# Local attention: where the second chunk's inverse roots, its key scalings and the first maxima stand in the order of work

## The chip, the cores and the metric

The kernel runs on one core of one Trainium2 chip. The metric is the device time of one execution in microseconds (us). The core's engines work side by side and meet through semaphores: TensorE (PE; its weight loads are shown as PEld), VectorE (DVE), ScalarE (ACT), GpSimd (POOL), and SyncE (SP), which issues the transfers of the main loop. PSUM is used as eight banks of 128 x 512 float32.

## The reference, cut to what matters

Four batches of 1024 tokens of width 128 go through two branches that are added to the input. The second branch has two layers, and the change lies in their local attention:

```
q, k, v = split(shift_token(x) @ wqkv, 3)        # 8 heads of width 64
q = l2norm(q) * qs;  k = l2norm(k) * ksc
q, k = rotary_xpos(q, k)
sim = einsum(q * 8, k of this window of 64 and of the one before)
sim = where(i < j or i > j + 64 or no key, -max, sim)
o = softmax(sim) @ v
x = x + o @ wo                                    # then a gated two-layer product
```

`l2norm` divides each head's vector by its length. The kernel rotates first and divides later: keys are multiplied by the inverse length, and queries get theirs as the scale of the softmax's exponential.

## The kernel before, in words

The loop over the batches (L452) runs four times. In each batch the first branch is worked off, and then the two layers `l` of the second. A layer works on two chunks of 512 tokens. For each chunk eight products give the keys (k = 0 to 3) and queries (k = 4 to 7); ACT copies and squares them, DVE multiplies them by the rotation tables (L1130, L1134) and adds (`rotated`, L1109). For the lengths, PE sums the squares (`sum_squares`, L771), ACT copies the sums (`copy_sums`, L1034), and PE transposes them (`turn_sums`, L779) into bank 4 for the first chunk and bank 5 for the second. DVE's `norms` (L1265) makes the inverse roots of these: eleven small instructions of `inv_root` (L308 to L313), and four that split the keys' part into three bfloat16 parts (L1274 to L1277). PE transposes that (`turn_norms`, L787), ACT copies it to `rT` (`copy_norms`, L922), and for each of the four key tiles PE spreads it over a bank (`spread_norms`, L797) and DVE multiplies the keys by it in place (`scale`, L1284).

Attention runs over eight tiles `t` of 128 tokens, two windows each; heads are worked in two groups `g` of four. The steps of a tile, with the names of the code:

- `window_scores` (PE, L639 a mask of two products, L647 32 products) into banks 0 and 1 for even tiles, 2 and 3 for odd ones; tile t from 2 on waits until the exponentials of tile t-2 have read their banks (`win_exp`);
- `window_maxima` (DVE, L1177 and L1179);
- `window_probs` (ACT, L930 four exponentials with their sums for group 0, L936 four for group 1; from tile 2 on it also waits until tile t-2's probabilities are transposed);
- `window_scale` (DVE: L1193, L1195 scale group 0; L1199, L1200 sum group 1 and invert). POOL (L512) scales group 1 with that;
- `window_turn` (PE, L661, four transposes into bank 4 and four into bank 5), copied by DVE (`window_lay`, L1186) and ACT (L946);
- `window_weigh` (PE, L677) into bank 7, copied by ACT (`window_out`, L952).

Tiles 0 to 3 need only the keys and queries of the first chunk; tile 4 is the first that reads keys of the second.

Each engine has one list of instructions, written by hand, and takes it in order; nothing but the order of the calls in the source and the semaphore waits sets when a step runs. Around the change the order is, on DVE:

```
scale(0, 2)
rotated(l, 1, B_QK - 1)
scale(0, 3)
norms(1)
window_maxima(l, 0)
window_maxima(l, 1)
for k in range(4):
    scale(1, k)
window_attention(l)
```

On PE it is the scores of tiles 0 and 1, then `turn_norms(1)` and the four `spread_norms(1, k)`, then `window_attention`, which for each t gives the scores of t+1, the weighing of t-2 and the transposes of t-1. ACT copies the norms first of all in its `window_attention` (L956). These lists run eight times, once in each layer of each batch. Below, "first layer" is l = 0 and "second layer" is l = 1; times are of the fourth batch.

## Time and profile before

| | |
|---|---|
| median of 3 runs | 1246.46 us (1242.74 to 1247.6) |
| the profiled execution, its own time | 1245.12 us |
| its span, first to last instruction | 1243.5 us |
| busy: PE, DVE, ACT, POOL | 83%, 70%, 60%, 8% of the span |
| mean granted TensorE clock | 0.941 |

Busy shares are averages over stages with different limits. A timeline row gives the start of a group of like instructions, how long it lasted, engine, line, what it writes and reads, how many there were, and in brackets the engine's idle time just before it with what ended that. The granted clock is 1.00 where TensorE has its full 2.4 GHz and 0.50 where it has 1.2 GHz.

### The profile page before, as it was taken

To read this page: it belongs to the slowest core of one execution; us is meant where nothing else is said; L and a number is where in the kernel's file an instruction comes from. 1 tells how busy PE (TensorE), PEld (TensorE's weight loads), DVE (VectorE), ACT (ScalarE), POOL (GpSimd) and SP (SyncE) were. 2 spreads that over 40 slices of the span, in tenths; PEclk is the share of its full clock that TensorE was granted. 3 is DMA by queue.
4 is the path that set the end of the run, shared out by engine and by line. 5 is a ranking of instruction groups with operands and counts; after the bars stand their busy time and mean duration, and the time that the engine had idled before them with its cause. 6 is when DMAs were issued, how large, how long until landed. Compare 5 with 4: busy or idle time off the path is not lost. (4 is left out here: it accounts for less than half of the span.)

```text
span 1243.5 us, 24701 instructions
## 1 busy us (share of the span) xinstructions
PE 1034.9 (83%) x9422; PEld 548.2 (44%) x9422; DVE 872.5 (70%) x1922; ACT 752.2 (60%) x1680; POOL 105.0 (8%) x100
## 2 busy tenths in 40 slices
PE   3988899789698889969968889987986888998797
PEld 3642553264364264326436336433634633632452
DVE  5749965984385995698447598478745779759863
ACT  0458675586256686559527659565843675855673
POOL 1100110020110020002030002000203000200110
PEclk9989899989799899999989989998997998999899
DMA  7003301410001310240010140033001024002300
GB/s 283 19 7 122 74 1 53 122 27 18 28 10 53 118 32 1 85 114 3 17 36 3 68 131 2 1 110 90 10 9 37 2 94 106 2 8 109 84 19 17
DMA packets 39200, 66.11 MB, mean 53 GB/s; under 512 B 5408, under 2 KB 19360, under 8 KB 37152
## 3 DMA queue, kind: packets, MB, share of 16 engines
q1 hardware_dynamic: 37920, 62.29, 16.2%
q10 hardware_dynamic: 1152, 2.10, 0.5%
q8 instruction: 82, 1.34, 0.5%
q14 instruction: 46, 0.38, 0.1%
HBM read 12.99 MB, written 2.10 MB: 12 GB/s over the span
## 5 line engine op out<-in xcount | busy, mean ns | idle before, releaser
L512 POOL TENSOR_TENSOR prob<-prob,recb 128x512 f32<-128x512 f32 x64 | 66.5, 1040 | 904.7 <-DVE recb L1200 904.7
L522 PE MATMUL bank<-hTz,wb_s 128*128 128x512 f32 x256 | 130.8, 624 | 0.1
L930 ACT ACTIVATE prob<-bank,negb,inv_norm 128x128 f32<-128x128 f32 x256 | 120.7, 575 | 0.1
L1044 ACT ACTIVATE raw<-bank,vec_s 128x512 f32<-128x512 f32 x128 | 89.1, 696 | 45.1 <-PE bank L522 25.1
L936 ACT ACTIVATE prob<-bank,negb,inv_norm 128x128 f32<-128x128 f32 x256 | 104.4, 595 | 0.0
L1130 DVE TENSOR_TENSOR pc<-raw,tab_s 128x512 f32<-128x512 f32 x128 | 87.6, 684 | 17.4 <-ACT raw L1044 17.3
L522 PE MATMUL bank<-hTz,w_s 128*128 128x512 f32 (+1 forms) x192 | 87.8, 602 | 12.2 <-DVE hTz L1225 12.2
L1134 DVE TENSOR_TENSOR ps_<-rot,tab_s 128x512 f32<-128x512 f32 x128 | 87.7, 685 | 10.9 <-DMA rot<-raw 10.4
L1109 DVE TENSOR_TENSOR qk<-pc,ps_ 128x512 f32<-128x512 f32 x128 | 87.6, 684 | 0.0
L1177 DVE TENSOR_REDUCE negb<-bank 128x8 f32<-128x1024 f32 x64 | 78.1, 1221 | 12.5 <-PE bank L647 12.0
L661 PE MATMUL bank<-ident_s,prob 128*128 128x128 f32 x512 | 79.1, 296 | 6.7 <-POOL prob L512 6.4
L522 PEld LDWEIGHTS bank<-hTz,wb_s 128*128 128x128 f32 x256 | 49.0, 198 | 72.0 <-issue 67.2
L930 ACT ACTIVATION_READ_ACCUMULATOR prob<-bank,negb,inv_norm 128x1 f32 x256 | 80.0, 324 | 0.0
L1048 ACT ACTIVATE sq<-bank 128x512 f32<-128x512 f32 x128 | 76.8, 600 | 4.9 <-PE bank L771 4.9
L647 PE MATMUL bank<-qk 64*64 64x128 f32 (+1 forms) x2048 | 79.3, 293 | 0.0
L1092 ACT ACTIVATE vS<-bank,bias 128x512 f32<-128x512 f32 (+1 forms) x48 | 32.9, 685 | 75.3 <-PE bank L522 75.3
L1332 DVE SCALAR_TENSOR_TENSOR oT<-bank,bias,vS 128x512 f32<-128x512 f32 (+1 forms) x48 | 36.0, 749 | 58.6 <-ACT vS L1092 58.6
L647 PEld LDWEIGHTS bank<-qk 64*64 64x64 f32 x2048 | 62.0, 145 | 31.2 <-issue 31.2
L522 PE MATMUL bank<-wb_s,hTz 128*128 128x512 f32 x128 | 75.5, 674 | 0.0
L677 PE MATMUL bank<-probT,vS 128*64 128x64 f32 x1024 | 66.3, 228 | 5.9 <-issue 5.9
L661 PEld LDWEIGHTS bank<-ident_s,prob 128*128 128x128 f32 x512 | 58.8, 149 | 17.7 <-POOL prob L512 11.2
L677 PEld LDWEIGHTS bank<-probT,vS 128*64 128x64 f32 x1024 | 52.6, 137 | 26.6 <-issue 20.5
(165 smaller groups left out, 2015.2 us busy)
## 6 DMA issues: line engine op xcount, KB each, us to landing
rot<-raw SPq DMA_DIRECT2D x256, 128.0 KB, 2.0
vS<-vB SPq DMA_DIRECT2D x24, 512.0 KB, 5.3
vS<-vB SPq DMA_DIRECT2D x8, 384.0 KB, 7.3
xn_tok<-x SPq DMA_DIRECT2D x5, 512.0 KB, 3.6
tab_s<-tabs SPq DMA_DIRECT2D x1, 2048.0 KB, 20.9
vS<-x SPq DMA_DIRECT2D x4, 512.0 KB, 3.7
out<-vS SPq DMA_DIRECT2D x8, 256.0 KB, 2.4
wb_s<-wb SPq DMA_DIRECT2D x1, 1536.0 KB, 16.7
```

Of the source, the lines that this page charges most:

```text
L522: mm = pe.matmul(bank[0:m, i % RING, 0:n], lhs, rhs, start=(q == 0), stop=(q == len(parts) - 1))
L647: mm = pe.matmul(dst[64 * half:64 * half + 64, g, (h + 1) * P - w:(h + 1) * P], qk[r, h, q0:q0 + 64], qk[r, 4 + h, q0 + 64 - w:q0 + 64], s ...
L661: mm = pe.transpose(turn_bank[g][:, h * P:(h + 1) * P], prob[:, t % 2, g, h, :], ident_s[:, :])
L677: mm = pe.matmul(head_bank[1][64 * g:64 * g + 64, h * P + 64 * half:h * P + 64 * half + 64], v, probT[:, t % 2, g, h, 64 * half:64 * half ...
L930: ins = act.activation(prob[:, t % 2, 0, h, :], s_bank[t % 2][:, 0, h * P:(h + 1) * P], ACT.Exp, bias=negb[:, t % 2, 0, h:h + 1], scale=qu ...
L936: ins = act.activation(prob[:, t % 2, 1, h, :], s_bank[t % 2][:, 1, h * P:(h + 1) * P], ACT.Exp, bias=negb[:, t % 2, 1, h:h + 1], scale=qu ...
L1044: act.activation(raw[:, jb % 4, :], bank[:, i % RING, :], ACT.Identity, scale=vec_s[:, g:g + 1]).then_inc(raw_rdy, 1)
L1048: act.activation(sq[:, jb % 4, :], bank[:, i % RING, :], ACT.Square)\
L1109: dve.tensor_tensor(qk[:, qk_tile(k), cc(c)], pc[:, j % 2, :], ps_[:, j % 2, :], ALU.add).then_inc(sum_rdy, 1)
L1130: dve.tensor_tensor(pc[:, j % 2, :], raw[:, jb % 4, :], ct, ALU.mult)
L1134: dve.tensor_tensor(ps_[:, j % 2, :], rot[:, jb % 4, :], st, ALU.mult).then_inc(prod_rdy, 1)
L1177: link(dve.tensor_reduce(b_, s_bank[t % 2].rearrange("p g (h k) -> p g h k", h=4), AX_X, ALU.max, negate=True))
```

## The change

On DVE the maxima of tiles 0 and 1 now stand ahead of the second chunk's inverse roots, and the maxima of tile 2 right behind these, ahead of `window_scale` of tile 0. The four scalings of the second chunk's keys, which stood in one piece, are put between the steps of tiles 1 and 2. `scale(0, 3)` changes places with the last `rotated`. On PE `turn_norms(1)` and the spreading follow with them into `window_attention`, and the scores of tile 0 no longer wait for the last `rotated`. On ACT `copy_norms(l, 1)` moves behind the exponentials of tile 1. As bank 4 and bank 5 hold tile 0's transposes by then, the second chunk's norms are spread over banks 6 and 7. Nothing is added to or taken from what is computed.

```diff
+        def side_bank(c, k):
+            return 4 + 2 * (k % 2) if c == 0 else 7 if k == 1 else 6
...
 # PE, window_scores
                             pe.wait_ge(side_free, side_n(l, 0, 3) + 1)
-                            pe.wait_ge(sum_rdy, pair(l, 1, B_QK - 1) + 1)
...
 # PE, window_turn
-                            if t == 0:
-                                pe.wait_ge(side_free, side_n(l, 1, 3) + 1)
...
 # PE, spread_norms(l, c, k)
+                        if c and k in (0, 3):
+                            pe.wait_ge(side_free, n)
+                        elif k >= 2:
+                            pe.wait_ge(side_free, n - 1)
+                        pe.matmul(bank[:, side_bank(c, k), :], ...
...
 # PE, window_attention
                             if 1 < t + 1 < TILES:
                                 window_scores(l, t + 1)
+                            if t == 1:
+                                turn_norms(l, 1)
+                                spread_norms(l, 1, 0)
+                                spread_norms(l, 1, 1)
+                            if t == 2:
+                                spread_norms(l, 1, 2)
                             if t >= 2:
                                 window_weigh(l, t - 2)
                             if t >= 1:
                                 window_turn(l, t - 1)
+                            if t == 2:
+                                spread_norms(l, 1, 3)
...
                         window_scores(l, 1)
-                        turn_norms(1)
-                        for k in range(4):
-                            spread_norms(1, k)
                         window_attention(l)
...
 # ACT, window_attention
-                        copy_norms(l, 1)
                         for t in range(TILES):
                             window_probs(l, t)
+                            if t == 1:
+                                copy_norms(l, 1)
...
 # DVE, window_attention
+                        window_maxima(l, 2)
                         for t in range(TILES):
-                            if 1 < t + 1 < TILES:
+                            if 2 < t + 1 < TILES:
                                 window_maxima(l, t + 1)
+                            if t in (1, 2):
+                                scale(1, 2 * t - 2)
                             if t >= 1:
                                 window_lay(l, t - 1)
+                            if t in (1, 2):
+                                scale(1, 2 * t - 1)
                             window_scale(l, t)
...
                         scale(0, 2)
+                        scale(0, 3)
                         rotated(l, 1, B_QK - 1)
-                        scale(0, 3)
-                        norms(1)
                         window_maxima(l, 0)
                         window_maxima(l, 1)
-                        for k in range(4):
-                            scale(1, k)
-                        window_attention(l)
+                        norms(1)
+                        window_attention(l, scale)
```

DVE, before, from the end of `norms(1)` (rsp) over the maxima of tiles 0 and 1 (negb), the four scalings (qk), `window_scale` of tile 0 (recb to recb) to the maxima of tile 2:

```order
L1276 CAST rsp<-nw 128x4x8
L1277 TENSOR_TENSOR rsp<-nw,rsp 128x4x8
L1177 TENSOR_REDUCE negb<-bank 128x8
L1179 TENSOR_TENSOR negb<-negb,inv_norm 128x8
L1177 TENSOR_REDUCE negb<-bank 128x8
L1179 TENSOR_TENSOR negb<-negb,inv_norm 128x8
L1284 TENSOR_TENSOR qk<-bank,qk 128x512 x4
L1193 RECIPROCAL recb<-sumb 128x4
L1195 TENSOR_TENSOR prob<-prob,recb 128x512
L1199 TENSOR_REDUCE sumb<-prob 128x4
L1200 RECIPROCAL recb<-sumb 128x4
L1177 TENSOR_REDUCE negb<-bank 128x8
```

The same place with the change, whose lines have other numbers (L1188 and L1190 are the maxima, L1300 a scaling, L1197 the copy of transposed probabilities), again from the end of `norms(1)`:

```order
L1293 TENSOR_TENSOR rsp<-nw,rsp 128x4x8
L1188 TENSOR_REDUCE negb<-bank 128x8
L1190 TENSOR_TENSOR negb<-negb,inv_norm 128x8
L1204 RECIPROCAL recb<-sumb 128x4
L1206 TENSOR_TENSOR prob<-prob,recb 128x512
L1210 TENSOR_REDUCE sumb<-prob 128x4
L1211 RECIPROCAL recb<-sumb 128x4
L1300 TENSOR_TENSOR qk<-bank,qk 128x512
L1197 COPY probT<-bank 128x512
L1300 TENSOR_TENSOR qk<-bank,qk 128x512
L1204 RECIPROCAL recb<-sumb 128x4
```

One maximum, that of tile 2, now stands between the inverse roots and `window_scale` of tile 0, where two maxima and four scalings stood; the maxima of tiles 0 and 1 come ahead of the roots, and the scalings one by one behind.

PE, with the change, from the scores of tile 1 on (L642 mask, L650 scores, L690 `turn_norms`, L702 spreading, L662 transposes of tile 0):

```order
L642 MATMUL bank<-cbf_s 128x512 x2
L650 MATMUL bank<-qk 64x128 x16
L642 MATMUL bank<-cbf_s 128x512 x2
L650 MATMUL bank<-qk 64x128 x16
L690 MATMUL bank<-cbf_s,rsp 24x128 x4
L702 MATMUL bank<-rT,cbf_s 128x512 x2
L662 MATMUL bank<-ident_s,prob 128x128 x8
L642 MATMUL bank<-cbf_s 128x512 x2
L650 MATMUL bank<-qk 64x128 x16
L702 MATMUL bank<-rT,cbf_s 128x512
```

Between the scores of tile 1 and those of tile 2 nothing stands any more; `turn_norms` and all four spreadings stood there before.

ACT, second layer, before, from the copy of the sums (L1034) over that of the norms (L922) to the exponentials of tile 0:

```order
L1034 ACTIVATE vS<-bank 128x512
L922 ACTIVATE rT<-bank 24x512
L930 ACT_TABLE_LOAD
L930 ACTIVATE prob,sumb<-bank,negb,inv_norm 128x128 x4
L936 ACTIVATE prob<-bank,negb,inv_norm 128x128 x4
```

The same place with the change, where L932 is the copy of the norms:

```order
L1045 ACTIVATE vS<-bank 128x512
L940 ACT_TABLE_LOAD
L940 ACTIVATE prob,sumb<-bank,negb,inv_norm 128x128 x4
L946 ACTIVATE prob<-bank,negb,inv_norm 128x128 x4
L940 ACTIVATE prob,sumb<-bank,negb,inv_norm 128x128 x4
L946 ACTIVATE prob<-bank,negb,inv_norm 128x128 x4
L932 ACTIVATE rT<-bank 24x512
```

The load of the exponential's table no longer stands behind the copy of the norms.

## Rows read from the trace of the kernel before

**Rows 1.** Windows: PE, PEld, DVE, ACT, POOL busy, clock, DMA; first layer, batches one, four.

```profile
128.73:144.73 16.00, 12.79 (x152) 7.72 (x156) 14.51 (x36) 8.84 (x32) 1.04 (x1) 0.74 0.38 88
...
1040.42:1056.42 16.00, 12.83 (x156) 7.94 (x156) 14.35 (x36) 8.85 (x32) 1.04 (x1) 0.75 0.39 91
```

**Rows 2.** Timeline of DVE, first layer.

```profile
1042.22 0.23 DVE L308 TENSOR_SCALAR nw<-bank 128x64 f32<-128x64 f32 x1 [0.81 <-PE bank L779]
...
1045.81 1.22 DVE L1177 TENSOR_REDUCE negb<-bank 128x8 f32<-128x1024 f32 x1
...
1047.15 1.22 DVE L1177 TENSOR_REDUCE negb<-bank 128x8 f32<-128x1024 f32 x1
...
1048.50 2.53 DVE L1284 TENSOR_TENSOR qk<-bank,qk 128x512 f32<-128x512 f32 x4
1050.94 0.17 DVE L1193 RECIPROCAL recb<-sumb 128x4 f32<-128x4 f32 x1
```

**Rows 3.** Timelines of PE and POOL, first layer.

```profile
1042.97 1.99 PE L647 MATMUL bank<-qk 64*64 64x64 f32 x32
...
1045.42 1.10 PE L647 MATMUL bank<-qk 64*64 64x128 f32 x32
...
1050.63 0.60 PE L639 MATMUL bank<-cbf_s 128*128 128x512 bf16 x2 [0.34 <-ACT prob L936]
...
1052.73 1.04 POOL L512 TENSOR_TENSOR prob<-prob,recb 128x512 f32<-128x512 f32 x1 [94.02 <-DVE recb L1200]
```

**Rows 4.** Timeline of ACT, first layer.

```profile
1046.89 0.59 ACT L922 ACTIVATE rT<-bank 24x512 bf16<-24x512 bf16 x1 [5.87 <-PE bank L787]
1047.38 0.43 ACT L930 ACTIVATE prob<-bank,negb,inv_norm 128x128 f32<-128x128 f32 x1
...
1050.48 0.43 ACT L930 ACTIVATE prob<-bank,negb,inv_norm 128x128 f32<-128x128 f32 x1
...
1054.97 0.60 ACT L946 ACTIVATE probT<-bank 128x512 f32<-128x512 f32 x1 [1.28 <-PE bank L661]
1055.46 0.45 ACT L930 ACTIVATE prob<-bank,negb,inv_norm 128x128 f32<-128x128 f32 x1
...
1059.52 0.52 ACT L930 ACTIVATE prob<-bank,negb,inv_norm 128x128 f32<-128x128 f32 x1
```

**Rows 5.** Timelines of ACT and DVE, second layer.

```profile
1162.84 1.28 ACT L930 ACT_TABLE_LOAD   x1
1164.14 0.46 ACT L930 ACTIVATE prob<-bank,negb,inv_norm 128x128 f32<-128x128 f32 x1
...
1170.47 1.22 DVE L1177 TENSOR_REDUCE negb<-bank 128x8 f32<-128x1024 f32 x1 [1.76 <-PE bank L647]
...
1172.34 0.45 ACT L930 ACTIVATE prob<-bank,negb,inv_norm 128x128 f32<-128x128 f32 x1
```

**Rows 6.** Timeline of PE, second layer.

```profile
1158.42 0.59 PE L639 MATMUL bank<-cbf_s 128*128 128x512 bf16 x2 [0.97 <-DVE qk L1284]
...
1160.51 1.10 PE L647 MATMUL bank<-qk 64*64 64x128 f32 x32
...
1167.45 1.03 PE L639 MATMUL bank<-cbf_s 128*128 128x512 bf16 x2 [1.09 <-ACT prob L936]
1168.42 1.99 PE L647 MATMUL bank<-qk 64*64 64x128 f32 x32
...
1175.29 0.66 PE L661 MATMUL bank<-ident_s,prob 128*128 128x128 f32 x4 [0.34 <-POOL prob L512]
```

**Rows 7.** Windows, columns as in rows 1: before, in and behind PE's pauses.

```profile
1046.90:1050.60 3.70, 1.34 (x4) 0.34 (x4) 3.63 (x8) 3.70 (x14) 0.00 (x0) 1.00 0.13 35
...
1052.60:1055.00 2.40, 2.32 (x13) 1.71 (x10) 2.23 (x6) 1.12 (x5) 1.04 (x1) 0.50 0.00 0
...
1162.20:1167.40 5.20, 1.76 (x5) 0.36 (x4) 4.93 (x10) 5.13 (x15) 0.00 (x0) 0.71 0.33 71
1167.40:1170.40 3.00, 2.95 (x35) 1.79 (x36) 1.27 (x3) 3.00 (x12) 1.04 (x1) 0.50 0.00 0
```

More of the change, by code:

```diff
@@ L670, in window_weigh @@
                         pe.wait_ge(v_shifted[t // TPC], 32 * (l + 1))
+                        if t == 0:
+                            pe.wait_ge(side_free, side_n(l, 1, 1) + 1)
                         if on(l, t):
@@ L681, in window_weigh, with turn_norms, spread_norms @@
                         mm.then_inc(win_heads, 1)
+                    def turn_norms(l, c):
+                        pe.wait_ge(rsp_rdy, l * CHUNKS + c + 1)
+                        for tt in range(TPC):
+                            mm = pe.transpose(bank[0:24, 6 + c, tt * 64:(tt + 1) * 64].bitcast(BF16),
+                                              rsp[:, c, tt, :], identb)
+                        mm.then_inc(rt_full, 1)
+                    def spread_norms(l, c, k):
+                        n = side_n(l, c, k)
+                        pe.wait_ge(rt_rdy, l * CHUNKS + c + 1)
+                        if c and k in (0, 3):
+                            pe.wait_ge(side_free, n)
+                        elif k >= 2:
+                            pe.wait_ge(side_free, n - 1)
+                        pe.matmul(bank[:, side_bank(c, k), :], seln[:, k * P:(k + 1) * P], rT[:, c, :], start=True,
+                                  stop=True).then_inc(side_full, 1)
                     def window_attention(l):
@@ L781, in turn_sums @@
                             mm.then_inc(sums_turned, 1)
-                        def turn_norms(c):
-                            pe.wait_ge(rsp_rdy, l * CHUNKS + c + 1)
-                            for tt in range(TPC):
-                                mm = pe.transpose(bank[0:24, 6 + c, tt * 64:(tt + 1) * 64].bitcast(BF16),
-                                                  rsp[:, c, tt, :], identb)
-                            mm.then_inc(rt_full, 1)
-                        def spread_norms(c, k):
-                            n = side_n(l, c, k)
-                            pe.wait_ge(rt_rdy, l * CHUNKS + c + 1)
-                            if c or k >= 2:
-                                pe.wait_ge(side_free, n - 1)
-                            pe.matmul(bank[:, 4 + 2 * (k % 2), :], seln[:, k * P:(k + 1) * P], rT[:, c, :], start=True,
-                                      stop=True).then_inc(side_full, 1)
                         def values(t):
@@ L822, in _ @@
                                 sum_squares(1, 0)
-                                turn_norms(0)
+                                turn_norms(l, 0)
                             if k >= 5:
-                                spread_norms(0, k - 5)
+                                spread_norms(l, 0, k - 5)
                             values(k)
-                        spread_norms(0, 3)
+                        spread_norms(l, 0, 3)
                         sum_squares(1, 1)
```

4 lines of the change are left out of this document (2 added, 2 removed).

## The prediction

> **What bounds the kernel now.** I read the page's part 1 and the chain that ended last first. No engine is at its limit over the whole span, and the chain passes from engine to engine, so the stage that is changed has to be read by itself. The second view is a table by stage (windows): of the 16 us that begin with the copy of the second chunk's sums in the first layer, DVE is busy 14.35 and ACT 8.85 [rows 1]; the first batch gives nearly the same figures, and I take the four batches as alike. Then come the timelines of the engines in that stretch. ACT stands idle 5.87 us until the norms are turned [rows 4], and its exponentials of tile 0 start at 1047.38. From tile 2 on ACT works without a pause: tile 2 starts at 1055.46 and tile 3 at 1059.52, 4.06 us per tile [rows 4]. So in a layer the end of attention is set by **when ACT comes to tile 2**, and whatever moves that moment moves all that follows; eight such moments (two layers, four batches) make the result.
>
> What decides that moment is not ACT's start. Tile 1's exponentials start at 1050.48, 3.10 behind tile 0's, so ACT is through with them near 1053.6; then it idles 1.28 until PE has tile 0's transposes [rows 4]. Those wait for POOL, which begins at 1052.73 [rows 3], 1.79 behind the first instruction of `window_scale` of tile 0 at 1050.94 [rows 2]. The chain is therefore DVE's list up to `window_scale` of tile 0, then POOL, transposes and ACT's copy, and DVE has no longer pause in it than the 0.81 ahead of the inverse roots [rows 2]. These stand where DVE would otherwise wait for the scores of tile 0: they run from 1042.22 to 1045.81, 3.59 us, while PE ends those scores at 1042.97 + 1.99 = 1044.96 [rows 2, 3].
>
> **The change, part by part.** DVE's work is the same; only its place differs. What is in front of `window_scale` of tile 0 loses four scalings (1048.50 to 1050.94, 2.44 us) and gains the maxima of tile 2 (1.34 us, the step from 1045.81 to 1047.15) [rows 2]. That alone would be 1.10 us earlier. Against it, the roots no longer fill the wait for the scores, and the maxima of tile 2 have a wait of their own: PE may not begin those scores before tile 0's exponentials have been read.
>
> First layer, in the times of the fourth batch. Maxima of tile 0 start at 1044.96 instead of 1045.81, so the exponentials, 1.57 behind, start at 1046.53 (0.85 earlier) and end 3.10 later at 1049.63. The scores of tile 1 end at 1045.42 + 1.10 = 1046.52 [rows 3]; maxima of tile 1 end at 1047.86 and the roots at 1051.45. The scores of tile 2 start 0.15 behind the exponentials, as before (1050.63 behind 1050.48) [rows 3, 4], at 1049.78. At TensorE's full clock a tile's scores take 1.60 (two tiles from 1158.42 to 1160.51 + 1.10), at half 2.96 (1167.45 to 1168.42 + 1.99) [rows 6]: they end at 1051.38 or 1052.74. The maxima of tile 2 therefore start at 1051.45 or 1052.74 and take 1.34; `window_scale` and POOL take 1.79 + 1.04 [rows 2, 3]; from POOL's end (1053.77) to ACT's copy it was 1.20 at half clock [rows 3, 4], and with four transposes in 0.66 [rows 6] I estimate 0.75 at full; the copy takes 0.49. Tile 2's exponentials start at 1056.86 with everything at full clock, 1057.31 with the transposes alone at half, 1058.60 with both at half: **1.40, 1.85 or 3.14 later** than 1055.46.
>
> Second layer. There the scores of tile 0 did wait for DVE (0.97) [rows 6]; the scaling that they wait for now stands one instruction of 0.61 earlier, so the scores of tiles 0 and 1 end at 1159.41 and 1161.00. The load of the exponential's table, 1.28 us behind the copied norms [rows 5], now falls into ACT's idle time. Exponentials of tile 0 start at 1160.98 instead of 1164.14, 3.16 earlier, and end at 1164.08; maxima of tile 1 end at 1162.34, roots at 1165.93; scores of tile 2 at 1165.83 or 1167.19; the maxima end at 1167.27 or 1168.53, POOL at 1170.10 or 1171.36. Tile 2's exponentials start at 1171.34 with all at full clock, 1172.60 with those scores alone at half, 1173.05 with both at half, against 1172.34 [rows 5]: **1.00 earlier, 0.26 later or 0.71 later**. The gain is small although ACT starts 3.16 earlier, because DVE's idle 1.76 ahead of tile 2's maxima [rows 5] lay off the chain before and lies on it now.
>
> Behind tile 2. PE comes to tile 3's scores only behind tile 0's transposes, and two scalings (0.61 each) stand among the steps of tile 2 on DVE. From tile 2's exponentials on: scores of tile 3 done after 1.1, then maxima 1.34, copy 0.6, two scalings, 1.79, POOL 1.04 and 0.75 for transposes make 7.85, while ACT needs 7.64 (4.06 + 3.10 + one copy): 0.2 lost, I take 0.3. Should those scores run at half clock, 1.36 more, so 1.6.
>
> Edits with one answer: the dropped waits cost and bring nothing in the first layer, where PE went from the transposed sums to the scores without a pause; the spreading waits for other banks, but for events that are over by then; the four spreadings (about 0.4 each) fill PE's pauses; POOL and the transfers have the same lists, and no DMA is moved or waits for a moved step, SP's queue included. If their cover went, the four spreadings would cost at most 1.5 us per stretch.
>
> **Which clock.** PE's pause grows. Between the scores of tile 1 and tile 2 it had the turned norms and four spreadings, 1.34 us busy of 3.70, and the granted clock fell from 1.00 to 0.50 behind that; in the second layer it was 1.76 of 5.20, and the scores of tile 2 ran at 0.50 [rows 7]. With the change nothing is left in that pause (3.1 us in both layers), and a second pause follows until the transposes. I take the first layer as now (transposes alone at half): 1.85 + 0.3 = 2.15. In the second layer the scores of tile 2 at half: 0.26, and behind it 0.95, midway between 0.3 and 1.6, as the second pause may bring a second fall: 1.2. Together 3.35 per batch, four times: **+13.4 us**. The profiled execution took 1245.12 us, 1.3 below the median of 1246.46; the forecast is 1258.5 us.
>
> The Trainium skill has a rule that speaks against this change ("TensorE: Matmul & The Clock Gate", section "Why this matters for your kernels"): leave no idle gaps between bursts of matmuls, or the clock drops back to half. By that rule, and the rows of the granted clock agree with it, the sum is nearer to +13 than to the +4 of a clock that holds.
>
> **Rivals.** (a) The clock holds at full behind the pauses: 1.40 + 0.3 - 1.00 + 0.3 = 1.0 per batch, +4 us, 1249 us. For it: in the first layer it was still 1.00 right up to the scores of tile 2 [rows 7]. Against it: it fell behind both pauses, and they had work in them. (b) Faster: ACT's earlier start is kept to the end, 0.85 + 3.16 = 4.0 per batch, -16 us, 1229 us. Its place is ACT's idle time between tiles 1 and 2; it holds if tile 0's transposes are ready when tile 1's exponentials end, near 1052.7 in the first layer, while DVE's list puts them at 1056.4 or later. Half of the gain would still be 1237. (c) The clock is at half in all the named steps: 3.14 + 1.6 + 0.71 + 1.6 = 7.05 per batch, +28 us, 1273 us. The orders of the two kernels show that the steps do move as described, so I leave no chance for a change without effect.
>
> **How the numbers follow.** Forecast 0.60, with its own range from 1253 to 1266 (the steps behind tile 2 at 0.3 or 1.6, the first layer's scores at either clock); (a) 0.22; (b) 0.09; (c) 0.09. The range of 1245 to 1268 leaves out (b) and (c). About 0.5%, 6.2 us, is what a measurement can tell from no change: below 1240.2 lies (b), 0.09; from there to 1252.7 lie (a) and the lowest of the forecast, 0.24; above, 0.67.
>
> **What would show it.** In the new profile ACT's exponentials of tile 0 should start, counted from the copy of the sums, some 0.9 us earlier in the first layer and 3.2 in the second; DVE should be idle some 3.5 us ahead of the maxima of tile 0 in the first layer and 1.3 in the second; ACT should idle over 3 us between tiles 1 and 2, ended by the transposes; and PE should stand still for some 3 us ahead of the scores of tile 2. An ACT without that pause would prove (b); a granted clock of 1.00 in the transposes and scores there, (a).

## The result

The changed kernel takes 1268.34 us (median of four runs, 1261.65 to 1274.84) against 1247.03 us for the kernel before (four runs, 1242.74 to 1250.55): the ratio is 1.0172, 95% interval 1.0108 to 1.0236. It is slower, as forecast, but by 21 us where 13.4 were predicted, and the time lies 0.3 us above the predicted range.

The profiled execution of the changed kernel took 1270.16 us, its span is 1268.5 us, 25.0 more than before. The page's first part shows the busy time of each engine, which hardly moved; the mean granted clock fell from 0.941 to 0.931.

```profile
PE 1036.3 (82%) x9350; PEld 557.5 (44%) x9422; DVE 873.9 (69%) x1922; ACT 755.9 (60%) x1680; POOL 104.8 (8%) x100
```

So nearly all of the 25 us are waiting. Where they arise is read from ACT's timeline, first layer of the fourth batch, which answers to [rows 4]: the copy of the sums, the first exponentials of tiles 0, 2, 3 and 4, and ACT's copies of the transposed probabilities of tiles 0 and 2 (L956).

```profile
1060.13 0.60 ACT L1045 ACTIVATE vS<-bank 128x512 f32<-128x512 f32 x1 [1.78 <-PE bank L801]
...
1064.84 0.46 ACT L940 ACTIVATE prob<-bank,negb,inv_norm 128x128 f32<-128x128 f32 x1 [4.11 <-DVE negb L1190]
...
1076.28 0.60 ACT L956 ACTIVATE probT<-bank 128x512 f32<-128x512 f32 x1 [4.30 <-PE bank L662]
1076.77 0.45 ACT L940 ACTIVATE prob<-bank,negb,inv_norm 128x128 f32<-128x128 f32 x1
...
1081.88 0.45 ACT L940 ACTIVATE prob<-bank,negb,inv_norm 128x128 f32<-128x128 f32 x1
...
1086.32 0.60 ACT L956 ACTIVATE probT<-bank 128x512 f32<-128x512 f32 x1 [0.42 <-PE bank L662]
1086.81 0.45 ACT L940 ACTIVATE prob<-bank,negb,inv_norm 128x128 f32<-128x128 f32 x1
```

Counted from the copy of the sums, tile 0's exponentials start at 4.71 instead of 6.96, and tile 2's at 16.64 instead of 15.04: ACT's earlier start is lost in an idle time of 4.30 us (1.28 before) that the transposes end. Then comes what the forecast did not have: tile 3 follows tile 2 after 5.11 us and tile 4 follows tile 3 after 4.93, where both steps were 4.06 before. From tile 4 on the step is 4.06 again.

PE and POOL in the same stretch (answers to [rows 3]; L642 mask, L650 scores, L662 transposes, L516 POOL):

```profile
1062.22 1.10 PE L650 MATMUL bank<-qk 64*64 64x64 f32 x32
...
1068.38 0.53 PE L642 MATMUL bank<-cbf_s 128*128 128x512 bf16 x1 [3.49 <-ACT prob L946]
1068.84 1.99 PE L650 MATMUL bank<-qk 64*64 64x128 f32 x32
...
1075.13 1.12 PE L662 MATMUL bank<-ident_s,prob 128*128 128x128 f32 x4 [0.82 <-POOL prob L516]
1076.04 1.06 PE L642 MATMUL bank<-cbf_s 128*128 128x512 bf16 x2
1077.03 1.91 PE L650 MATMUL bank<-qk 64*64 64x128 f32 x32
...
1082.76 0.38 PE L642 MATMUL bank<-cbf_s 128*128 128x512 bf16 x1 [1.09 <-DVE qk L1300]
...
1085.19 1.10 PE L662 MATMUL bank<-ident_s,prob 128*128 128x128 f32 x8
...
1074.03 1.04 POOL L516 TENSOR_TENSOR prob<-prob,recb 128x512 f32<-128x512 f32 x1 [94.58 <-DVE recb L1211]
...
1084.10 1.04 POOL L516 TENSOR_TENSOR prob<-prob,recb 128x512 f32<-128x512 f32 x1 [5.62 <-DVE recb L1211]
```

PE stands still for 3.49 us ahead of tile 2's scores. Those then take 1.99, and those of tile 3 1.91, where 1.10 is their time at full clock. Later PE waits 1.09 for a key scaling (L1300) ahead of tile 4's scores. DVE's timeline (answers to [rows 2]): maxima of tiles 0, 2 and 3 (L1188), `window_scale` of tile 0 and of tile 2 (L1204), and between the last two a scaling.

```profile
1063.37 1.23 DVE L1188 TENSOR_REDUCE negb<-bank 128x8 f32<-128x1024 f32 x1 [1.22 <-PE bank L650]
...
1070.89 1.23 DVE L1188 TENSOR_REDUCE negb<-bank 128x8 f32<-128x1024 f32 x1 [0.91 <-PE bank L650]
...
1072.24 0.17 DVE L1204 RECIPROCAL recb<-sumb 128x4 f32<-128x4 f32 x1
...
1079.01 1.23 DVE L1188 TENSOR_REDUCE negb<-bank 128x8 f32<-128x1024 f32 x1 [1.65 <-PE bank L650]
...
1081.71 0.69 DVE L1300 TENSOR_TENSOR qk<-bank,qk 128x512 f32<-128x512 f32 x1
1082.32 0.17 DVE L1204 RECIPROCAL recb<-sumb 128x4 f32<-128x4 f32 x1
```

The windows of the same stretch (answers to [rows 7]; the clock is the third number from the end) are: PE's pause, scores of tile 2 with turned norms, transposes of tile 0 with scores of tile 3, and what follows.

```profile
1064.90:1068.38 3.48, 0.00 (x0) 0.11 (x2) 3.10 (x11) 3.48 (x14) 0.00 (x0) 1.00 0.70 149
1068.38:1072.04 3.66, 2.98 (x38) 1.92 (x37) 2.54 (x8) 3.46 (x13) 0.00 (x0) 0.51 0.00 2
1073.20:1078.94 5.74, 4.92 (x43) 3.37 (x43) 4.05 (x9) 2.66 (x11) 2.08 (x2) 0.52 0.01 3
1078.94:1086.30 7.36, 6.25 (x115) 5.00 (x118) 6.66 (x12) 6.04 (x19) 1.04 (x1) 1.00 0.01 2
```

The half clock begins as PE resumes behind an empty pause and lasts until tile 3's scores are done. Read in the same way, the eight stretches (two layers, four batches) give two sums for each kernel: **T2**, the starts of tile 2's exponentials behind the copy of the sums (here 16.64), and **T24**, the time from there to tile 4's (here 10.04; a steady 8.12 each would make 65.0). They grew by 9.0 and 18.7 us, together 27.7; the rest of the program took 2.7 less. All the runs, with these sums from the profiled executions:

| kernel | median us | ratio, 95% interval | T2 | T24 |
|---|---|---|---|---|
| before | 1247.03 | | 125.3 | 65.1 |
| changed | 1268.34 | 1.0172 (1.0108 to 1.0236) | 134.3 | 83.8 |
| 1: maxima of tile 2 back | 1260.21 | 1.0129 (1.0101 to 1.0158) | 124.1 | 82.2 |
| 2: scalings moved only | 1274.06 | 1.0228 (1.0208 to 1.0249) | 140.4 | 75.7 |
| 3: no scalings | 1264.40 | 1.0155 (1.0111 to 1.0199) | 132.5 | 74.4 |
| 4: pauses filled | 1261.68 | 1.0132 (1.0092 to 1.0172) | 132.9 | 70.5 |
| 5: before, table early | 1243.62 | 0.9969 (0.9946 to 0.9991) | 122.2 | 65.3 |
| 6: before, two scalings later | 1247.69 | 0.9990 (0.9966 to 1.0013) | 125.0 | 65.4 |
| 7: 5 and 6 | 1245.70 | 0.9996 (0.9964 to 1.0028) | 120.8 | 65.9 |
| 8: 1 and 4 | 1261.41 | 1.0088 (1.0063 to 1.0113) | 131.1 | 71.3 |
| 9: 8, second filling moved | 1255.81 | 1.0064 (1.0037 to 1.0092) | 115.9 | 86.0 |
| 10: 9, scalings sooner | 1252.43 | 1.0021 (0.9990 to 1.0052) | 117.0 | 81.9 |
| 11: 3 and 4 | 1256.14 | 1.0060 (1.0022 to 1.0099) | 132.8 | 65.2 |
| 12: before, table early, pauses filled | 1238.27 | 0.9921 (0.9894 to 0.9948) | 121.6 | 65.0 |

T2 and T24 together give the start of tile 4; they have to be read together, as a later tile 2 can hide a limit that lies behind it. Executions of one kernel differ by 1 to 22 us, as the clock also varies in other parts of the batch (last section), so a profiled execution's T2 and T24 are compared, and for the whole the ratios, which go by executions of the kernel before taken alongside (medians 1245.99 to 1247.72) and leave out the three longest of experiment 10.

### The profile page after: what moved, and what is told of

Same layout as the page of the kernel before. It is cut to its first block and busy times, and to the rows that moved or that the text cites. A ratio compares the mean times of both kernels' runs of the same rounds, so it can differ in the third digit from the quotient of the medians.

```text
span 1268.5 us, 24609 instructions
## 1 busy us (share of the span) xinstructions
PE 1036.3 (82%) x9350; PEld 557.5 (44%) x9422; DVE 873.9 (69%) x1922; ACT 755.9 (60%) x1680; POOL 104.8 (8%) x100
## 5 line engine op out<-in xcount | busy, mean ns | idle before, releaser
L516 POOL TENSOR_TENSOR prob<-prob,recb 128x512 f32<-128x512 f32 x64 | 66.5, 1039 | 930.1 <-DVE recb L1211 930.1
L940 ACT ACTIVATE prob<-bank,negb,inv_norm 128x128 f32<-128x128 f32 x256 | 117.0, 515 | 30.4 <-DVE negb L1190 30.4
L1188 DVE TENSOR_REDUCE negb<-bank 128x8 f32<-128x1024 f32 x64 | 78.3, 1223 | 38.2 <-PE bank L650 37.7
L946 ACT ACTIVATE prob<-bank,negb,inv_norm 128x128 f32<-128x128 f32 x256 | 100.7, 537 | 0.0
L662 PE MATMUL bank<-ident_s,prob 128*128 128x128 f32 x512 | 82.2, 301 | 12.3 <-POOL prob L516 11.7
L650 PE MATMUL bank<-qk 64*64 64x128 f32 (+1 forms) x2048 | 85.0, 309 | 0.0
L650 PEld LDWEIGHTS bank<-qk 64*64 64x64 f32 x2048 | 66.8, 154 | 33.0 <-issue 33.0
L526 PEld LDWEIGHTS bank<-hTz,wb_s 128*128 128x128 f32 x256 | 48.7, 196 | 71.3 <-issue 66.4
L956 ACT ACTIVATE probT<-bank 128x512 f32<-128x512 f32 x64 | 41.1, 642 | 54.0 <-PE bank L662 54.0
L642 PE MATMUL bank<-cbf_s 128*128 128x512 bf16 x80 | 33.5, 457 | 47.5 <-ACT prob L946 35.0
L662 PEld LDWEIGHTS bank<-ident_s,prob 128*128 128x128 f32 x512 | 59.1, 150 | 29.8 <-POOL prob L516 18.3
```

The source lines that it names most:

```text
L526: mm = pe.matmul(bank[0:m, i % RING, 0:n], lhs, rhs, start=(q == 0), stop=(q == len(parts) - 1))
L650: mm = pe.matmul(dst[64 * half:64 * half + 64, g, (h + 1) * P - w:(h + 1) * P], qk[r, h, q0:q0 + 64], qk[r, 4 + h, q0 + 64 - w:q0 + 64], s ...
L662: mm = pe.transpose(turn_bank[g][:, h * P:(h + 1) * P], prob[:, t % 2, g, h, :], ident_s[:, :])
L940: ins = act.activation(prob[:, t % 2, 0, h, :], s_bank[t % 2][:, 0, h * P:(h + 1) * P], ACT.Exp, bias=negb[:, t % 2, 0, h:h + 1], scale=qu ...
L946: ins = act.activation(prob[:, t % 2, 1, h, :], s_bank[t % 2][:, 1, h * P:(h + 1) * P], ACT.Exp, bias=negb[:, t % 2, 1, h:h + 1], scale=qu ...
L1188: link(dve.tensor_reduce(b_, s_bank[t % 2].rearrange("p g (h k) -> p g h k", h=4), AX_X, ALU.max, negate=True))
```

## The experiments

**1. The maxima of tile 2 back behind `window_scale` of tile 0.**

```diff
-                        window_maxima(l, 2)
                         for t in range(TILES):
-                            if 2 < t + 1 < TILES:
+                            if 1 < t + 1 < TILES:
                                 window_maxima(l, t + 1)
```

> The change with one step put back: the maxima of tile 2 stand behind window_scale of tile 0 again. Theory (DVE's order delays tile 2's exponentials by about 9 us in all, and PE's list behind tile 2, with half clock and the wait of tile 4's scores, by about 18 us): window_scale of tile 0 starts right behind the inverse roots, 1.3 to 2.2 us earlier in each of the eight stretches; PE's spreading then ends last, so 1.0 to 1.5 us per stretch are kept and the part behind tile 2 stays: 1256 to 1261 us. Rival (the clock alone, since PE's pause is the longer one): the pause stays as it is, 1265 to 1270 us.

1260.21 us, as the theory said. T2 falls by 10.2 us, to just under that of the kernel before: without these maxima ahead of `window_scale` nothing of tile 2's delay is left. T24 stays at 82.2, so it is a separate loss.

**2. The inverse roots ahead of the first maxima again as well**, so that of the change the moved scalings, spreadings and copy of the norms are left (and the exchanged `scale(0, 3)`).

```diff
+                        norms(1)
                         window_maxima(l, 0)
                         window_maxima(l, 1)
-                        norms(1)
```

> Only the second half of the change: inverse roots and maxima in the old order on DVE, the key scalings (with the turning, copying and spreading of the norms) still between the steps of tiles 1 and 2. Theory: exponentials of tile 0 back at the old time in the first layer; tile 2's exponentials within 1 us of the old time, held by PE's spreading, which waits for the copy behind tile 1's exponentials; the loss behind tile 2 stays near 2.3 us per stretch: 1260 to 1267 us. Rival (the loss comes from the roots that no longer fill DVE's wait): most of it is gone, 1247 to 1253 us.

Both missed: 1274.06 us, the slowest of all. DVE and POOL were early here, but PE and ACT were not. PE and POOL in the second layer, fourth batch (L702 is the spreading):

```profile
1191.85 1.03 PE L642 MATMUL bank<-cbf_s 128*128 128x512 bf16 x2 [5.53 <-ACT prob L946]
1192.82 1.99 PE L650 MATMUL bank<-qk 64*64 64x128 f32 x32
...
1196.01 1.03 PE L702 MATMUL bank<-rT,cbf_s 24*128 24x512 bf16 x2 [0.68 <-ACT rT L932]
1196.97 1.97 PE L662 MATMUL bank<-ident_s,prob 128*128 128x128 f32 x8
...
1192.81 1.04 POOL L516 TENSOR_TENSOR prob<-prob,recb 128x512 f32<-128x512 f32 x1 [83.55 <-DVE recb L1211]
```

POOL is done at 1193.85, and tile 0's transposes begin 3.12 later, at 1196.97: in PE's list the scores of tile 2 (at half clock behind a pause of 5.53), the turned norms, a wait for ACT and two spreadings stand ahead of them. Part of the 3.12 is the half clock; the rest is the place of the moved steps in PE's list, where the forecast had put the spreadings into PE's pauses for nothing.

**3. No scaling, turning and spreading of the second chunk's norms**: the calls of `scale(1, k)`, `turn_norms(l, 1)`, `copy_norms(l, 1)` and `spread_norms(l, 1, k)` are dropped, and the second chunk's keys stay unscaled.

> The change without any scaling of the second chunk's keys: their turning, copying, spreading and multiplying are left out, with the wait of tile 4's scores for them, so the second chunk's keys stay unscaled. Theory: tile 4's step returns from 4.93 to 4.06 us (8 times 0.87), and 0.4 to 0.8 us of spreading and scaling leave each stretch, while the half clock stays: 1254 to 1259 us. Rival (the clock alone): a few spreadings less on PE change nothing, 1265 to 1270 us. Rival (the scalings are the whole loss): 1243 to 1248 us.

1264.40 us, between the theory and the first rival and within neither. Tile 4's step is 4.07 in all eight stretches (4.92 to 4.93 in the changed kernel), so that delay hangs on the scalings; tile 3's remains, 4.6 to 6.0.

**4. PE's pauses filled** with products whose results are not used: twelve behind the scores of tile 1, six between the halves of tile 0's transposes.

```diff
+                        for _ in range(n):
+                            pe.matmul(bank[:, at, :], identb, wmask[0], start=True, stop=True, skip_group_check=True)
...
+                        fill(12, 4)
                         for t in range(TILES):
                             if 1 < t + 1 < TILES:
                                 window_scores(l, t + 1)
...
                         for g in range(2):
+                            if t == 0 and g == 1:
+                                for _ in range(6):
+                                    pe.matmul(bank[:, 5, :], identb, wmask[0], start=True, stop=True, skip_group_check=True)
                             pe.wait_ge(win_norm[g], on(l, t) + 1)
```

> The change with PE kept at work in its two pauses: 12 extra products of 512 columns into the free bank 4 behind the scores of tile 1, and 6 into bank 5 between tile 0's two groups of transposes; nobody reads them. Theory: the granted clock stays at 1.00 in most of the stretches, scores of tiles 2 and 3 take 1.6 instead of 3.0 us; DVE's 0.9 ahead of the maxima of tile 2 goes, tile 3's step comes down by 0.5 to 1.0, tile 4's stays at 4.9: 1254 to 1260 us. Rival (the clock is the whole loss): 1245 to 1250 us. Rival (the order alone): 1266 to 1270 us.

1261.68 us, a little above the theory's range. PE and ACT in the first layer of the fourth batch: the first filling, scores of tiles 2 and 3, ACT's exponentials of tiles 2, 3 and 4.

```profile
1056.86 2.76 PE L711 MATMUL bank<-cbf_s 128*128 128x512 bf16 x12
...
1060.73 1.10 PE L650 MATMUL bank<-qk 64*64 64x128 f32 x32
...
1067.17 1.10 PE L650 MATMUL bank<-qk 64*64 64x128 f32 x32
...
1067.34 0.45 ACT L949 ACTIVATE prob<-bank,negb,inv_norm 128x128 f32<-128x128 f32 x1
...
1071.40 0.52 ACT L949 ACTIVATE prob<-bank,negb,inv_norm 128x128 f32<-128x128 f32 x1
...
1076.15 0.45 ACT L949 ACTIVATE prob<-bank,negb,inv_norm 128x128 f32<-128x128 f32 x1
```

With the clock held, the scores take 1.10 and tile 3's step is 4.06: its loss was the half clock. Against the changed kernel T2 falls as well, by 1.4, so the loss is not merely moved ahead. Tile 4's step is still 4.75. In the four second layers the second filling itself ran at half clock (2.7 to 2.8 us for its six products), the scores behind it at 1.10. In the Trainium skill, "TensorE: Matmul & The Clock Gate", section "Why this matters for your kernels", the rule is to leave no idle gaps between bursts; this run agrees (T24 falls by 13.3 us).

**11. Experiments 3 and 4 together.**

> The changed kernel with PE's pauses filled as in the first kernel with extra products, and without the second chunk's key scaling, its turned norms and their spreading (that part is left out). Theory (half clock makes tile 3's step, the last scaling tile 4's): both steps at 4.1 us, the sum over the eight stretches from tile 2's start to tile 4's 65 to 66 us, as in the kernel before; the start of tile 2 still late by 0.5 to 1 us a stretch: 1249 to 1257 us. Rival (something else in the new order holds tile 4's step, such as the maxima of tile 3): the step stays at 4.7 us, 1256 to 1262.

1256.14 us and T24 65.2, as in the kernel before: the half clock and the scalings together account for what was lost behind tile 2, as long as tile 2 is as late as here (T2 132.8); experiments 9 and 10 show limits behind an earlier one. That lateness has two sources. In the first layers it is the maxima of tile 2: POOL ends 15.2 to 15.6 us behind the copy of the sums, against 13.34 in the kernel before. In the second layers the second filling adds to them: tile 0's second half of transposes begins 0.7 to 0.8 behind POOL's end.

**8. Experiments 1 and 4 together.**

> The changed kernel with both of the causes taken away that earlier runs pointed to: the maxima of tile 2 back behind window_scale of tile 0, and extra products (whose results are not used) in both of PE's pauses. Theory (what is left is tile 4's step, whose scores wait for the last key scaling, 0.7 us in each of eight stretches, about 5 us): the sum of tile 2's starts is at most that of the kernel before, tile 3's step 4.1 us, tile 4's 4.7 us: 1247 to 1254 us. Rival 1 (the two causes overlap, so taking both away gives little more than one): 1257 to 1261. Rival 2 (once both are gone ACT's earlier start is kept): below 1243.

1261.41 us, hardly better than either alone, and T2 is 131.1 and not below 125. The time is near that of rival 1, the reason is another: in all eight stretches the second filling held back the second half of tile 0's transposes, which begins 1.05 to 2.56 us behind POOL's end (0.05 in experiment 9). In the second layer of the fourth batch, where POOL ended at 1183.99, the filling itself ran at half clock:

```profile
1183.99 2.77 PE L660 MATMUL bank<-cbf_s 128*128 128x512 bf16 x6
1186.55 1.01 PE L665 MATMUL bank<-ident_s,prob 128*128 128x128 f32 x4
```

**9. The second filling between the turned norms and the spreadings**, where PE waits for ACT's copy.

```diff
                                 turn_norms(l, 1)
+                                fill(5, 5)
                                 spread_norms(l, 1, 0)
...
-                            if t == 0 and g == 1:
-                                for _ in range(6):
-                                    pe.matmul(bank[:, 5, :], identb, wmask[0], start=True, stop=True, skip_group_check=True)
```

> As the last kernel of the runs before (maxima of tile 2 back behind window_scale of tile 0, PE's pauses filled with products whose results are not used), but the second lot of products, now five, stands between the turned norms and their spreading, where PE waits 1.3 us for ACT, instead of between the two halves of tile 0's transposes. Theory (in that kernel the lot itself held the second half of the transposes back, by 1.4 us at full clock and 2.8 at half; without it what is left is tile 4's step, 0.7 us in each stretch): the copy of tile 0's transposes comes 1.2 to 2.6 us earlier than there, the sum of tile 2's starts falls below 122 us (125 in the kernel before), tile 3's step stays at 4.1 us, tile 4's at 4.7: 1241 to 1249 us. Rival 1 (the pauses cost time whatever stands in them): still 1255 to 1261. Rival 2 (the products keep the clock only where they stand right ahead of the transposes): the clock falls again, tile 3's step is 5 us and more, 1250 to 1257.

T2 falls to 115.9, 9.4 us less than in the kernel before, as the theory said. But T24 rises to 86.0, so that tile 4 starts no earlier than in experiment 8 (T2 and T24 together 202.0 against 202.3), and 1255.81 us lies within both rivals' times. First layer, fourth batch, PE and then ACT's exponentials of tiles 2, 3 and 4:

```profile
1067.97 1.10 PE L650 MATMUL bank<-qk 64*64 64x128 f32 x32
...
1071.70 0.66 PE L662 MATMUL bank<-ident_s,prob 128*128 128x128 f32 x4 [0.64 <-POOL prob L516]
...
1074.07 0.38 PE L642 MATMUL bank<-cbf_s 128*128 128x512 bf16 x1 [1.09 <-DVE qk L1306]
1074.37 1.99 PE L650 MATMUL bank<-qk 64*64 64x128 f32 x32
...
1068.14 0.45 ACT L947 ACTIVATE prob<-bank,negb,inv_norm 128x128 f32<-128x128 f32 x1
...
1072.88 0.45 ACT L947 ACTIVATE prob<-bank,negb,inv_norm 128x128 f32<-128x128 f32 x1
...
1079.67 0.45 ACT L947 ACTIVATE prob<-bank,negb,inv_norm 128x128 f32<-128x128 f32 x1
```

Tile 3's scores are at full clock, and its step is 4.74 all the same: tile 1's transposes wait for POOL, which waits for DVE. Then PE waits for the last scaling, and the clock falls behind that wait, not ahead of the transposes as rival 2 had it: tile 4's scores take 1.99. So it is in the four first layers, where tile 4's step is 6.79; in the second layers these scores take 1.10 and the step is 5.23.

**10. The last two scalings one step sooner, with their spreadings on PE.**

```diff
 # PE
                         for t in range(TILES):
+                            if t == 2:
+                                spread_norms(l, 1, 2)
                             if 1 < t + 1 < TILES:
                                 window_scores(l, t + 1)
...
                             if t == 2:
-                                spread_norms(l, 1, 2)
+                                spread_norms(l, 1, 3)
...
-                            if t == 2:
-                                spread_norms(l, 1, 3)
...
 # DVE
                         for t in range(TILES):
+                            if t == 2:
+                                scale(1, 2)
                             if 1 < t + 1 < TILES:
                                 window_maxima(l, t + 1)
-                            if t in (1, 2):
-                                scale(1, 2 * t - 2)
+                            if t == 1:
+                                scale(1, 0)
+                            if t == 2:
+                                scale(1, 3)
                             if t >= 1:
                                 window_lay(l, t - 1)
-                            if t in (1, 2):
-                                scale(1, 2 * t - 1)
+                            if t == 1:
+                                scale(1, 1)
```

> The same, and the last two key scalings stand one step sooner: the third ahead of the maxima of tile 3, the fourth right behind them, with their spreadings. Theory (tile 4's step is 4.7 us because the scores of tile 4 wait for the last scaling, so that PE's weighing of tile 1 and the first half of tile 2's transposes come behind POOL's end): tile 4's step falls to 4.1 to 4.3 us, and the whole by 3 to 5 us against the last kernel: 1237 to 1245 us, a version that could be faster than both. Rival (tile 4's step is set by window_scale of tile 2, whose place in DVE's list is not moved): the step stays at 4.7 and the time at the last kernel's.

Tile 4's step does fall to 4.07 everywhere, as the theory said, but tile 3's rises to 6.1 to 6.2: PE now waits for the third scaling ahead of the last spreading (1.47 us in the stretch below), and tile 1's transposes stand behind that. 1252.43 us is no difference from the kernel before that shows, and not the 1237 to 1245 of the theory. (The profiled execution took 1264.62, so only its stretches are read.) In the window from the maxima of tile 1 to the copy of tile 1's transposes (second layer, fourth batch) the clock is 1.00 and DVE, the third engine, is busy 13.19 of 14.26, with one wait of 0.36 at the end:

```profile
1180.74:1195.00 14.26, 11.40 (x137) 6.42 (x138) 13.19 (x34) 11.02 (x39) 2.08 (x2) 1.00 0.21 46
```

So with the other causes gone **DVE's list is the bound** up to tile 4: what is moved behind tile 2 is paid behind tile 2. In this stretch tile 4's exponentials start 24.10 behind the copy of the sums, against 24.40 in the kernel before. The old order of the same list can do better. In the same stretch of experiment 12, which keeps it, tile 4 starts at 22.84: from the copy of the sums to the end of `window_scale` of tile 2 DVE is busy for nearly the same time (18.72 of 19.67, here 18.85 of 21.41), but here it stands idle for 1.22 ahead of the first maxima, a wait that the roots filled before. In four of the eight stretches (three first layers and one second) tile 4 starts at 25.5 to 25.7: in these tile 0's scores ran at half clock, and that idle time is 3.3 to 3.5. In the first layers of the kernel before those scores ran at half clock too, but the roots filled the wait, and tile 4 starts at 23.2.

**5. The kernel before with the table load in ACT's idle time.**

```diff
+                        act.activation(eps_s[0:1, 1:2], eps_s[0:1, 0:1], ACT.Exp)
                         copy_norms(l, 1)
```

> The kernel before with one more exponential of a single number on ACT ahead of the copy of the second chunk's norms, so that the table load of 1.28 us falls into ACT's idle time. Theory (the moment at which ACT comes to tile 2 sets the end of attention, and in the second layer it follows from DVE's list and from the scores of tile 2, which wait for the exponentials of tile 0): the exponentials of tile 0 come 1.2 us earlier in the second layer, the scores of tile 2 with them, and tile 2's exponentials follow by 0.7 to 1.2 us; in the first layer no table is loaded there and nothing moves. Four second layers: 1241 to 1244 us against 1246. Rival 1 (ACT's earlier start is given back whole in the pause between tiles 1 and 2): 1246. Rival 2 (ACT's earlier start counts in full in both kernels, so the changed kernel lost more than 25 us elsewhere): also 1241, but then with ACT's pause between tiles 1 and 2 unchanged.

1243.62 us, in the theory's range; tile 2 starts at 15.64 to 15.67 instead of 16.19 to 16.31 in the second layers of batches two to four, which is 0.5 to 0.7 earlier and a little less than expected, and T24 stays.

**6. The kernel before with two of its scalings behind `window_scale` of tile 0.** The four spreadings also get a bank each (4 to 7), with their waits.

```diff
-                        for k in range(4):
-                            scale(1, k)
+                        scale(1, 0)
+                        scale(1, 1)
...
                             window_scale(l, t)
+                            if t == 0:
+                                scale(1, 2)
+                                scale(1, 3)
```

> The kernel before with only two of the four scalings of the second chunk moved behind window_scale of tile 0; all four spreadings stay between the scores of tiles 1 and 2 on PE, one bank each, so PE keeps its work in the pause. Theory (the changed kernel's loss comes from the maxima of tile 2 ahead of window_scale and from PE's pauses; moving scalings alone is sound): window_scale of tile 0 comes 1.2 us earlier in the first layer, POOL with it, and tile 2's exponentials 0.5 to 1.2 us earlier; in the second layer, where DVE idles 1.8 us ahead of the maxima of tile 2, 0 to 0.5. Tile 3's and tile 4's steps stay at 4.1 us. Together 1239 to 1244 us. Rival (spreading and scaling between the steps of a tile delays the transposes by itself): tile 2's exponentials no earlier or up to 0.6 later, 1246 to 1251.

No difference that shows: 0.9990, with T2 lower by 0.3 us in all, so the theory missed, and 1247.69 us is the rival's time. In the first layers POOL starts 0.9 to 1.2 us earlier, and tile 2's exponentials only 0.2 to 0.4: PE still has tile 2's scores (1.2 to 1.7 us) and tile 0's transposes (2.0) wholly or partly at half clock ahead of ACT's copy. In the second layers tile 2 is up to 0.4 later.

**7. Experiments 5 and 6 together.**

> The last two edits together, a version meant to be faster than either kernel. Theory: they act in different layers for the most part, so their gains add up: 1236 to 1241 us. Rival (the second layer's gain is the same microsecond twice): 1241 to 1244.

T2 falls by 4.5 us, but the ratio, 0.9996, shows no gain, and 1245.70 us lies above both expected times; the profiled execution lost some 10 us elsewhere (last section). Inconclusive for the whole.

**12. The kernel before, table load early, PE's pauses filled.**

```diff
-                        for k in range(4):
-                            spread_norms(1, k)
+                        fill(3)
+                        spread_norms(1, 0)
+                        spread_norms(1, 1)
+                        fill(5)
+                        spread_norms(1, 2)
+                        spread_norms(1, 3)
```

> The kernel before with the table load in ACT's idle time and, in addition, eight products (whose results are not used) among the spreadings of the second chunk's norms, where PE waits for ACT and for DVE's first scalings. The four scalings stay in one piece ahead of window_scale of tile 0. Theory (DVE's list up to tile 4 holds the same work in every order, so the order of before loses nothing there, and what it can still win is the half clock behind PE's pauses): scores of tile 2 and tile 0's transposes run at full clock, tile 2's exponentials start 0.4 to 0.6 us earlier in the first layer and 1.0 to 1.5 in the second, and the steps of tiles 3 and 4 stay at 4.06, so that it is kept to the end: 1238 to 1242 us, faster than either kernel. Rival 1 (ACT's start at tile 2 is given back in tiles 3 and 4 here as well, as in the last runs): steps above 4.3, 1243 to 1247. Rival 2 (the products don't hold the clock, as the waits between them are what counts): tile 2 no earlier than with the table load alone, 1242 to 1245.

1238.27 us, in the theory's range and faster than either kernel. Second layer, fourth batch: the scores of tile 2 and the second half of tile 0's transposes on PE, and ACT's copy of the sums and exponentials of tiles 2 and 3.

```profile
1169.05 1.10 PE L647 MATMUL bank<-qk 64*64 64x128 f32 x32
...
1171.74 0.66 PE L661 MATMUL bank<-ident_s,prob 128*128 128x128 f32 x4 [1.00 <-POOL prob L512]
...
1158.21 0.60 ACT L1044 ACTIVATE vS<-bank 128x512 f32<-128x512 f32 x1 [2.00 <-PE bank L776]
...
1172.93 0.45 ACT L939 ACTIVATE prob<-bank,negb,inv_norm 128x128 f32<-128x128 f32 x1
...
1176.99 0.52 ACT L939 ACTIVATE prob<-bank,negb,inv_norm 128x128 f32<-128x128 f32 x1
```

Tile 2 starts at 14.72 instead of 16.20, and the step behind it stays at 4.06. The profiled execution is the longest of the six (1245.73 us), and in two of its stretches the scores of tiles 0 and 1 ran at half clock, which is likely to put its T2 above that of the others. If all eight stretches gained what those of the fourth batch did (0.33 in the first layer, 1.48 in the second), that would be 7.2 of the some 10 us that the ratio stands for; where the rest arises is not shown.

## Why the prediction was right in direction and wrong in size

- **What bounds the kernel.** "In a layer the end of attention is set by when ACT comes to tile 2" held for the kernel before (experiments 5 and 12 keep what they win there) and not for the changed one: with scalings among the steps of tiles 1 and 2, tiles 3 and 4 have limits of their own (experiments 9 and 10).
- **Tile 2's exponentials.** Predicted 1.85 later in each first layer and 0.26 in each second, 8.4 us in eight; T2 rose by 9.0 (7.9 in the four first layers and 1.1 in the four second). That the hoisted maxima do this is shown by experiment 1. The steps under the sum were less good: in three of the four first layers tile 0's scores ran at full clock (1.10 against 1.99 [rows 3]), so tile 0's exponentials came 2.2 us earlier and not 0.85, and tile 2's scores ran at half, where I had full clock (in the kernel before they took 1.53 in the fourth batch, so the clock fell within them already, which I had not read). The two misses cancel: 1.5 to 1.6 later there. In the first batch, where tile 0's scores were at half clock, tile 2 came 3.2 later, my case of both steps at half. In the second layers the sum is right by luck alone: 1.8 later in the first batch, 0.05 to 0.4 earlier in the other three. I had taken the four batches as alike, and they were not.
- **"Behind tile 2" is the step that failed.** I took 0.3 in the first layer and 0.95 in the second, 5.0 us in eight; measured were 18.7 us, 1.9 to 2.8 in a stretch. My chain gave ACT's copy of tile 2's transposes 7.85 us behind tile 2's exponentials; in the stretch above it is 9.55: tile 3's scores done after 2.17 and not 1.1, as mask and scores ran at half clock; from the scores' end (1078.94) over maxima, scalings, copy and `window_scale` to POOL's end (1085.14) 6.20 against 5.99; and 1.18 from POOL's end to the copy, not 0.75. That last piece I had not seen: tile 4's scores wait for the fourth scaling, PE takes them, the weighing and then all eight transposes after POOL, where I had four. I had priced the half clock at 1.36 more and given it half weight in one layer and none in the other; and I followed only one chain, through DVE. Tile 3's own step hangs on another, PE's list (its mask and scores at half clock, then a spreading, the weighing and tile 1's transposes). Filling the pauses takes 13.3 of the 18.7 away, leaving out the scalings 9.4, and both together 18.6 (experiments 4, 3 and 11): the two causes overlap, and how the loss is split between them depends on which is taken away first.
- **Free edits.** The spreadings in PE's pauses, costed at nothing, are not free: in experiment 2 they hold back the transposes, and in experiments 9 and 10 PE waits for a scaling ahead of tile 4's scores or of a spreading. In the changed kernel itself DVE and POOL were later still, so there the place in front of the transposes cost nothing.
- **Rivals.** (a), a clock that holds, fell: the windows show 0.51 and 0.52. (b), ACT's earlier start kept, fell: ACT's pause is 4.30. (c), half clock in all steps, 1273, came nearest in the sum, though for tile 2 it forecast more than was measured (15.4 against 9.0) and behind tile 2 less (12.8 against 18.7). Of the signs that I named, PE's 3 us pause, ACT's pause and the earlier exponentials of the second layer (3.28) were there; DVE's idle time ahead of the first maxima was 1.22 and not 3.5 in the first layer, but for the first batch (3.25).

## What to carry to other kernels

When a step is moved behind the moment that sets the end, cost the next two or three moments again, each along every engine's list: the engine that bounds them may be the one whose work was moved, and then the order alone wins nothing, or loses where the moved work had filled a wait. A pause of TensorE is paid twice, as waiting and as slower matmuls in the steps behind it; price both for every chain. Here the gain lay in leaving the order as it was and putting cheap work into TensorE's and ScalarE's pauses, placed so that nothing needed waits behind it.

## What the runs showed of the hardware

The clock fell to 0.51 behind a pause of 3.48 us in which PE ran nothing, although the window of the pause itself still shows 1.00. A filling is no cure by its presence: six products took 1.46 us at full clock and 2.77 at half, and in experiment 8 that came straight out of the next step. A pause of nearly the same length did not always have the same effect: in the first branch of the third batch PE stops for 1.27 us in the kernel before and for 1.28 in experiment 7. The clock falls to 0.50 in both, but over ten microseconds soon behind the pause it is 0.87 in the one and 0.51 in the other. First the kernel before, then experiment 7:

```profile
657.68 0.61 PE L538 MATMUL bank<-cbf_s 128*128 128x512 bf16 x2 [1.27 <-DVE a_prob L1146]
...
660.00:670.00 10.00, 10.00 (x188) 6.85 (x186) 8.86 (x14) 7.12 (x14) 0.00 (x0) 0.87 0.01 3
```

```profile
660.32 0.60 PE L542 MATMUL bank<-cbf_s 128*128 128x512 bf16 x2 [1.28 <-DVE a_prob L1155]
...
662.00:672.00 10.00, 9.82 (x108) 6.68 (x112) 6.91 (x11) 5.20 (x9) 0.00 (x0) 0.51 0.01 2
```

From the product behind the second layer's attention to the next batch's copy of sums experiment 7 took 4 us longer than the kernel before in two of the three batches, and 1 us in the other. What decides between the two I did not settle; it is part of why executions of one kernel differ.
